# A fused gated-FFN, mixture-of-experts, adapter and quantised-FFN kernel: another order of weight staging in stage one, the gate's hidden layer as VectorE products, results moved out by ScalarE

## The chip, the cores and the metric

The kernel runs on one core of one Trainium2 chip. The metric is the device time of one execution in microseconds (us). The core has TensorE (matrix products, "PE"; its weight loads are "PEld"), VectorE ("DVE"), ScalarE ("ACT"), GpSimd ("POOL") and SyncE ("SP"), which here issues nearly all transfers. The engines run their own instruction streams in order and wait for each other on semaphores.

## The reference

Two layers over x of 8 batches x 256 tokens x 256 features. Only layer 0's first half is touched in its computation by the change; the rest decides what runs behind it.

```python
def _gated_ffn(x, wi0, wi1, wo):                       # D_MODEL 256, D_FF 1024
    return gelu(x @ wi0) * (x @ wi1) @ wo
# layer 0, conditioning
share_out  = _gated_ffn(x, sWi0, sWi1, sWo)            # the same weights for all batches
expert_out = _gated_ffn(x[b], Wi0[l[b]], Wi1[l[b]], Wo[l[b]])   # one expert per batch
gate_in = concatenate([expert_out[:, 0], share_out[:, 0]])      # token 0 of each batch, 512 wide
weights = softmax(relu(gate_in @ g0) @ g1)             # g0 512x256, g1 256x2
y = expert_out * w0 + share_out * w1
# layer 0, FFN: layernorm, router over 8 experts, top 2 of them, y + sum of their outputs
# layer 1, conditioning: per batch an adapter (256 -> 64 -> 256), residual, layernorm
# layer 1, FFN: per-tensor quantised linear 256 -> 1024, gelu, quantised linear 1024 -> 256, residual
```

## The kernel before

**Stages.** Stage one (to about 320 us) computes share_out, expert_out, the gate, the mix y, its layernorm and the router's logits, batch by batch. Then come the routing (tables of which token goes to which block), the mixture of experts (39 blocks of 128 rows, 350 to 548 us), the adapter and the quantised FFN (the "third stage" below, from about 582 us). They follow one another; each begins with data of the one before.

**Stage one, one round.** Batch i is one round of NP = 8 positions p. Positions 0 to 3 are the shared FFN (output S_out), 4 to 7 the expert's (output E_out). Weights and inputs are f32, split into two f16 parts (hi and lo), so each product is three f16 products. In position p TensorE runs `up` (24 products of 256 columns, L597 to L599), into PSUM banks that alternate; ScalarE takes GELU (L422), VectorE multiplies (`hid`, L530), ScalarE copies hid to f16 (L439), VectorE subtracts for the lo part (L540), and TensorE runs `down` (12 products, L618 to L621) two positions later (LAG = 2). So in a round TensorE's order is up(0), down(6 of the batch before), up(1), down(7 of the batch before), up(2), down(0), up(3), down(1), and so on. The up of a position waits for hid of two positions before. down(0) waits until E_out of the batch before has been moved out of PSUM, down(4) until S_out has; both moves (`evac`, L462) are VectorE's, in positions 2 and 5.

**Weights.** Per round Wi0, Wi1, Wo of the batch's expert and one expert's gate/up and down weights of the later stage are loaded into `stage` (two buffers of 1 MB: 0 holds Wi0, then Wo, then the down weights; 1 holds Wi1, then gate/up). Nine pieces (NCONV) are converted, hi by ScalarE (L435), lo by VectorE (L552): piece 0 and 1 are Wi1's halves, 2 and 3 Wi0's, 4 and 5 Wo's, 6 and 7 gate/up, 8 down. PIECES lists which piece falls into which position, [[0, 1], [2], [3], [4], [5], [6], [7], [8]]; the first round has PIECES_0. up(4) waits for four pieces. SyncE waits for a buffer's last conversion before it issues the next load; its order in a round is Wi1, Wi0, gate/up, Wo, the stores of the batch two before (residual_rows and xn_rows), the residual load, down weights.

**The gate, one round later.** For batch i-1, in round i: TensorE turns token 0's rows into four columns (`columns`, L630, behind down(0)); VectorE copies them to gT (slot 1, L468); TensorE multiplies each column with its part of g0 in f32 (`hidden`, L635, eight passes, behind down(1)); VectorE forms relu times g1, one row per output, on one partition (slot 2, L472); GpSimd the exponential (L386); VectorE the softmax (slot 3); TensorE spreads the two weights over the partitions (`weights`, L640); VectorE copies them, scales S_out (L484) and mixes (L486, slot 4, position 5), which sends y_done. Then GpSimd adds the residual (L390), VectorE takes statistics (slot 5) and normalises (slot 6), GpSimd applies gamma and beta (L399, L400), TensorE transposes (L648) and forms the router's logits (L655, behind `hidden`), after VectorE's copy of xnT (slot 7, L510). Behind the last round the last batch's gate runs alone, with `keep_warm` products (512 columns, results not used, L161) between its steps.

**Third stage.** TensorE computes f = 0 to 7 blocks of the hidden layer (L1523), ScalarE the GELU (L1427, list GELU), VectorE the largest absolute value (L1473); then the maximum is spread (L1506), the bias is added to PSUM by one-row products (`add_bias`, L1529, three per bank), VectorE and ScalarE quantise units (L1483, L1488, L1433), TensorE multiplies (L1551), and the results are scaled, added (L1500) and stored.

## Time and profile before

| | us |
|---|---|
| median of 3 runs | 639.29 |
| lowest, highest run | 633.54, 640.07 |
| profiled execution, its own time | 641.2 |
| span of its instructions | 639.3 |
| TensorE, VectorE, ScalarE, GpSimd busy | 586.3, 429.9, 282.4, 166.2 |
| stage one, first to last product of the layer | about 310 |

All rows come from one profiled execution. "Busy" of TensorE counts a product until its end in the pipeline, so products overlap in the record: one of 256 columns lasts 0.27 us, and the next starts 0.109 us after it at the full clock. The idle time in brackets is that of the engine before an instruction, and the name behind the arrow is what ended it.

### The profile page before, as it was taken

The numbers are of one execution on the slowest core, as the hardware profiler recorded it, in microseconds if no ns is written. First come the engines' busy times: TensorE is split into PE (matmuls) and PEld (weight loads), VectorE is DVE, ScalarE is ACT, GpSimd is POOL, SyncE is SP. The second block draws the span as 40 slices with busy tenths as digits, with TensorE's granted clock in tenths as the row PEclk, the third lists the DMA queues.
The fourth block names the chain that finished last, engine by engine and source line by source line (L and its number), as shares of the span: only waits on it lengthen the run. The fifth ranks groups of instructions, "written<-read, shape, count | busy, mean of one in ns | idle before, by whom it ended". The sixth has DMA issues, their size and how long they took to land. (4 is left out here: it accounts for less than half of the span.)

```text
span 639.3 us, 13074 instructions
## 1 busy us (share of the span) xinstructions
PE 586.3 (92%) x4275; PEld 429.3 (67%) x4276; DVE 429.9 (67%) x750; ACT 282.4 (44%) x412; POOL 166.2 (26%) x252
## 2 busy tenths in 40 slices
PE   7899989999999999999687899899999999896885
PEld 4687878878788888877346466566666665462354
DVE  2976996969698796969557244344444665498893
ACT  4755644645455454535010233233333334186852
POOL 1000121202012120302300355355555553560001
PEclk9999999999999999999977999899999999897958
DMA  7974164444535354451200236511111111710003
GB/s 254 307 233 162 34 203 144 151 162 158 170 86 185 123 197 130 149 180 49 66 1 0 65 89 184 201 57 57 57 57 57 57 58 34 238 34 0 1 1 131
DMA packets 51709, 72.33 MB, mean 113 GB/s; under 512 B 9125, under 2 KB 42277, under 8 KB 51686
## 3 DMA queue, kind: packets, MB, share of 16 engines
q1 hardware_dynamic: 47942, 61.79, 30.0%
q0 software_dynamic: 3744, 10.23, 4.9%
q8 instruction: 15, 0.25, 0.2%
q14 instruction: 8, 0.07, 0.0%
HBM read 60.60 MB, written 11.40 MB: 113 GB/s over the span
## 5 line engine op out<-in xcount | busy, mean ns | idle before, releaser
L597 PE MATMUL psum_half<-xt_area,ffn_area 128*128 (+1 forms) x512 | 139.6, 273 | 3.1 <-DVE ffn_area L552 1.7
L599 PE MATMUL psum_half<-xt_area,ffn_area 128*128 (+1 forms) x512 | 139.5, 273 | 0.0
L598 PE MATMUL psum_half<-xt_area,ffn_area 128*128 (+1 forms) x512 | 139.5, 273 | 0.0
L552 DVE SCALAR_TENSOR_TENSOR ffn_area<-stage,ffn_area 128x1024 f16<-128x1024 f32 x46 | 63.1, 1387 | 25.4 <-ACT ffn_area L435 25.4
L618 PE MATMUL psum_half<-ffn_area,hid_hl 128*128 128x256 f16 x256 | 69.9, 273 | 8.4 <-DVE E_out L462 6.9
L422 ACT ACTIVATE gelu_g<-psum_half 128x512 f32<-128x512 f32 x64 | 38.2, 596 | 86.0 <-PE psum_half L599 86.0
L621 PE MATMUL psum_half<-ffn_area,hid_hl 128*128 128x256 f16 x256 | 69.8, 273 | 0.0
L620 PE MATMUL psum_half<-ffn_area,hid_hl 128*128 128x256 f16 x256 | 69.8, 273 | 0.0
L1083 DVE SCALAR_TENSOR_TENSOR hid<-psum_half,xb_sb,gelu_g 128x512 f32<-128x512 f32 x39 | 29.3, 751 | 47.8 <-PE psum_half L1144 47.7
L530 DVE SCALAR_TENSOR_TENSOR hid<-psum_half,gelu_g 128x512 f32<-128x512 f32 x64 | 44.1, 689 | 24.7 <-ACT gelu_g L422 22.4
L1142 PE MATMUL psum_half<-moe_area,S_out 128*128 x156 | 59.1, 379 | 1.0 <-DVE S_out L1068 1.0
L1143 PE MATMUL psum_half<-moe_area,S_out 128*128 x156 | 59.1, 379 | 0.0
L1144 PE MATMUL psum_half<-moe_area,S_out 128*128 x156 | 59.1, 379 | 0.0
L990 POOL DMA_INDIRECT moe_rows<-ffn_area,xb_sb x39 | 39.7, 1018 | 70.5 <-DVE ffn_area L1076 61.3
L597 PEld LDWEIGHTS psum_half<-xt_area,ffn_area 128*128 128x128 f16 x512 | 50.6, 99 | 9.8 <-issue 2.3
L435 ACT ACTIVATE ffn_area<-stage 128x1024 f16<-128x1024 f32 x46 | 47.4, 1050 | 22.0 <-DMA stage<-in_Wo 19.7
L599 PEld LDWEIGHTS psum_half<-xt_area,ffn_area 128*128 128x128 f16 x512 | 50.1, 98 | 5.8
L598 PEld LDWEIGHTS psum_half<-xt_area,ffn_area 128*128 128x128 f16 x512 | 50.1, 98 | 5.7
L439 ACT ACTIVATE hid_hl<-hid 128x512 f16<-128x512 f32 x64 | 40.0, 625 | 30.8 <-DVE hid L530 22.5
L540 DVE TENSOR_TENSOR hid_hl<-hid,hid_hl 128x512 f16<-128x512 f32 x64 | 48.2, 754 | 2.4 <-ACT hid_hl L439 2.3
L386 POOL TENSOR_TENSOR tiny<-tiny 1x2 f32<-1x2 f32 x8 | 5.5, 692 | 169.6 <-DVE tiny L475 169.6
L1019 ACT ACTIVATE hid_hl<-psum_half 128x512 f16<-128x512 f32 x39 | 23.3, 597 | 55.2 <-PE psum_half L1152 55.2
(228 smaller groups left out, 1149.5 us busy)
## 6 DMA issues: line engine op xcount, KB each, us to landing
stage<-in_Wi SPq DMA_DIRECT2D x16, 1024.0 KB, 4.9
stage<-in_guT SPq DMA_DIRECT2D x8, 1024.0 KB, 4.9
stage<-in_Wo SPq DMA_DIRECT2D x7, 1024.0 KB, 5.9
stage<-in_dnT SPq DMA_DIRECT2D x8, 512.0 KB, 3.5
ffn_area<-moe_rows SPq DMA_DIRECT2D x16, 256.0 KB, 4.0
xb_sb<-in_x SPq DMA_DIRECT2D x8, 256.0 KB, 2.8
residual_rows<-xb_sb SPq DMA_DIRECT2D x8, 256.0 KB, 6.0
xn_rows<-XN SPq DMA_DIRECT2D x8, 256.0 KB, 6.2
```

Of the source, the lines that this page charges most:

```text
L435: nc.scalar.activation(hi, src, ACT.Copy, scale=scale).then_inc(conv_hi, 1)
L540: nc.vector.tensor_tensor(hid_hl[:, q, 1], hid[:, :, :], hid_hl[:, q, 0], ALU.subtract).then_inc(hl_done, 1)
L552: nc.vector.scalar_tensor_tensor(flat3(lo), src, scale, flat3(hi), ALU.mult, ALU.subtract).then_inc(conv_lo, 1)
L597: nc.tensor.matmul(o, wh[:, k, f], XTh[:, k, tok], start=(k == 0), stop=False)
L598: nc.tensor.matmul(o, wh[:, k, f], XTl[:, k, tok], start=False, stop=False)
L599: last = nc.tensor.matmul(o, wl[:, k, f], XTh[:, k, tok], start=False, stop=(k == KD - 1))
L618: nc.tensor.matmul(pD[:, t, 0:D], hh, woh[:, f, :], start=(p % PAIRS == 0 and c == 0), stop=False)
L620: nc.tensor.matmul(pD[:, t, 0:D], hh, wol[:, f, :], start=False, stop=False)
L621: last = nc.tensor.matmul(pD[:, t, 0:D], hl, woh[:, f, :], start=False, stop=(p % PAIRS == PAIRS - 1 and c == 1))
L1142: nc.tensor.matmul(bank[:, :], xgT[:, 0, k, :], wh, start=(k == 0), stop=False)
L1143: nc.tensor.matmul(bank[:, :], xgT[:, 1, k, :], wh, start=False, stop=False)
L1144: last = nc.tensor.matmul(bank[:, :], xgT[:, 0, k, :], wl, start=False, stop=(k == KD - 1))
```

## The change

It has these parts.

1. **Moves out of PSUM.** `evac` is a ScalarE copy with a scale (ACT.Copy), no longer VectorE's. It stands ahead of GELU in positions 2 (E_out) and 6 (S_out); both also wait for y_done of the batch that used the buffer before.
2. **Gate.** g1 is loaded to all 128 partitions (g1_all), gT's four columns are multiplied with g0's four parts on VectorE, one tensor_scalar and three scalar_tensor_tensor over 128x256, summed in gprod; TensorE then multiplies ones (128x128) with gprod in f32, which leaves the sum over partitions on all of them. The logits, the softmax and the weights are formed on all partitions, so the product `weights` goes. Slot 4 (scale and mix) moves from position 5 to the end of position 4.
3. **Staging.** The pieces' order is [[2, 3], [0], [1], [4], [5], [6], [7], [8]]; in the first round [[], [0, 1], [2, 3], [4], [5, 6], [8], [7], []]. up(4) waits for pieces 0 and 2 alone, up(6) for 1 and 3; down(4) for piece 4, down(6) for piece 5. Down weights have a place of their own: for batch 1 in the early area, from batch 2 on in the parts of xt_area of batches 0 and 1. SyncE's order in a round is Wo, down weights, stores, residual, gate/up, next Wi0, next Wi1.
4. **After stage one.** keep_warm products are added: two ahead of each of the adapter's last three transposes and four behind, ten in place of six ahead of the third stage's products, fourteen ahead of the wait for the last GELU, where the fourth add_bias moves behind the maximum. The GELU of f = 2 is split in two. GpSimd's bias_parts comes behind adapt_pool.

```diff
+        dn1_in = early[:, 6 * nw:8 * nw].rearrange("p (k n) -> p k n", k=KE)[:, :, 2 * D:3 * D]
+        dn_in = xt_area[:, :].bitcast(F32).rearrange("p (k n) -> p k n", k=KE)[:, :, 0:D]
...
-        PIECES = [[0, 1], [2], [3], [4], [5], [6], [7], [8]]
-        PIECES_0 = [[], [0, 1], [2, 3], [4], [5], [6], [7], [8]]
+        PIECES = [[2, 3], [0], [1], [4], [5], [6], [7], [8]]
+        PIECES_0 = [[], [0, 1], [2, 3], [4], [5, 6], [8], [7], []]
...
+        def converted(i, *us):
+            order = [u for part in pieces_of(i) for u in part]
+            return i * NCONV + max(order.index(u) for u in us) + 1
+...
                def wo_in(i):
                     e = expert_of(i)
+                    sp.wait_ge(conv_lo, converted(i, 2, 3))
                     sp.dma_start(stage[:, 0, :].rearrange("p (c d) -> p c d", c=FC),
                                  w_of(Wo, e).rearrange("e (c p) d -> p (e c) d", p=P)).then_inc(buf_in[0], 16)
+                def gu_in(i):
+                    sp.wait_ge(conv_lo, converted(i, 0, 1))
+                    sp.dma_start(in_k(1), guT[bass.ds(i, 1), :, :].rearrange("e (k p) f -> p (e k) f", p=P)
+                                 ).then_inc(buf_in[1], 16)
...
+                def next_wi(i):
+                    e = expert_of(i + 1)
+                    sp.wait_ge(conv_lo, converted(i, 4, 5))
+                    wi0_in(e)
+                    sp.wait_ge(conv_lo, converted(i, 6, 7))
+                    wi1_in(e)
...
-                sp.dma_start(g1_row, g1T.rearrange("(a j) d -> a j d", a=1)).then_inc(gate_in, 16)
+                sp.dma_start(g1_all, g1T.rearrange("j d -> (j d)").partition_broadcast(P).rearrange("p (j d) -> p j d", j=2)
+                             ).then_inc(gate_in, 16)
...
-                wi_in(1)
-                more_in(1)
-                load_down(1)
-                with sp.Fori(2, NB) as i:
-                    wi_in(i)
-                    more_in(i)
+                e = expert_of(1)
+                sp.wait_ge(conv_lo, converted(0, 8))
+                wi0_in(e)
+                sp.wait_ge(conv_lo, converted(0, 5, 7))
+                wi1_in(e)
+                down_in(1, dn1_in, dn_loaded)
+                wo_in(1)
+                gu_in(1)
+                next_wi(1)
...
+                def batch(i):
+                    wo_in(i)
+                    down_in(i, dn_in, dn_loaded)
                     store_xn(i - 2)
                     load_residual(i - 1)
-                    load_down(i)
+                    gu_in(i)
+                with sp.Fori(2, NB - 1) as i:
+                    batch(i)
+                    next_wi(i)
+                batch(NB - 1)
...
+                def evac(dst, count):
+                    act.wait_ge(dn_done, count)
+                    nc.scalar.activation(dst[:, :, :], pD[:, :, 0:D], ACT.Copy,
+                                         scale=1.0 / (SH * SW)).then_inc(ev_done, 1)
...
+                        if p == LAG and not first:
+                            if not (isinstance(i, int) and i == 1):
+                                act.wait_ge(y_done, i - 1)
+                            evac(E_out, i * NP)
+                        if p == PAIRS + LAG:
+                            if not first:
+                                act.wait_ge(y_done, i)
+                            evac(S_out, i * NP + PAIRS)
                         act.wait_ge(up_done, n + 1)
...
-                def evac(dst, count):
-                    dve.wait_ge(dn_done, count)
-                    nc.vector.tensor_scalar(dst[:, :, :], pD[:, :, 0:D], 1.0 / (SH * SW), None,
-                                            ALU.mult).then_inc(ev_done, 1)
...
                     if slot == 1:
                         dve.wait_ge(gt_done, g + 1)
-                        nc.vector.tensor_copy(gT, pR[:, 0:4]).then_inc(gTc_done, 1)
+                        lk(nc.vector.tensor_copy(gT, pR[:, 0:4]))
+                        lk(nc.vector.tensor_scalar(gprod, g0_sb[:, 0, :], gT[:, 0:1], None, ALU.mult))
+                        for c in range(1, 2 * KD):
+                            step = nc.vector.scalar_tensor_tensor(gprod, g0_sb[:, c, :], gT[:, c:c + 1], gprod,
+                                                                  ALU.mult, ALU.add)
+                            if c < 2 * KD - 1:
+                                lk(step)
+                        step.then_inc(gprod_done, 1)
...
-                        nc.vector.tensor_scalar(w2row, ex2, rs1, None, ALU.mult).then_inc(w_done, 1)
+                        lk(nc.vector.tensor_scalar(wbc, ex2, rs1, None, ALU.mult))
...
                     if slot == 4:
-                        dve.wait_ge(wb_done, g + 1)
-                        lk(nc.vector.tensor_copy(wbc, pR[:, 0:2]))
...
                     if p == PAIRS:
-                        pe.wait_ge(conv_lo, i * NCONV + 4)
+                        pe.wait_ge(conv_lo, converted(i, 0, 2))
+                    if p == PAIRS + 2:
+                        pe.wait_ge(conv_lo, converted(i, 1, 3))
...
                     if step == "hidden":
-                        pe.wait_ge(gTc_done, g + 1)
-                        for c in range(2 * KD):
-                            last = nc.tensor.matmul(pR[0:1, 0:D], gT[:, c:c + 1], g0_sb[:, c, :],
-                                                    start=(c == 0), stop=(c == 2 * KD - 1))
-                        last.then_inc(hg_done, 1)
-                    if step == "weights":
-                        pe.wait_ge(w_done, g + 1)
-                        nc.tensor.matmul(pR[:, 0:2], ones[0:1, :], w2row, start=True, stop=True).then_inc(wb_done, 1)
+                        pe.wait_ge(gprod_done, g + 1)
+                        nc.tensor.matmul(pR[:, 0:D], ones[:, :], gprod, start=True, stop=True).then_inc(hg_done, 1)
...
+                    if b >= NB - 3:
+                        keep_warm(pe, pL[1], 2)
...
+                if step == NB + 2:
+                    keep_warm(pe, pL[1], 4)
...
-        GELU = [(0, 0, 2), (1, 0, 2), (0, 2, 4), (1, 2, 4)] + [(f, 0, 4) for f in range(2, FC - 1)] + [
-            (FC - 1, 0, 2), (FC - 1, 2, 3), (FC - 1, 3, 4)]
+        GELU = [(0, 0, 2), (1, 0, 2), (0, 2, 4), (1, 2, 4)] + [(2, 0, 2), (2, 2, 4)] + [
+            (f, 0, 4) for f in range(3, FC - 1)] + [(FC - 1, 0, 2), (FC - 1, 2, 3), (FC - 1, 3, 4)]
...
-            keep_warm(pe, pL[1], 6)
+            keep_warm(pe, pL[1], 10)
...
-            for n in range(4):
+            for n in range(3):
                 add_bias(halves[0][:, n, :])
+            keep_warm(pe, pL[1], 14)
             pe.wait_ge(g_done, gelu_ready(FC - 1, 4))
             max_everywhere(pe, hmax, pR, ht_rdy, hd_dn)
+            add_bias(halves[0][:, 3, :])
```

## Rows read from the trace of the kernel before

**Rows 1.** Sums by stretch: stretch, length, busy us by engine (instructions), granted clock, DMA share.

```profile
core 0: us, PE busy (x) PEld busy (x) DVE busy (x) ACT busy (x) POOL busy (x), PEclk, DMA share, GB/s
9.30:319.90 310.60, 292.90 (x2539) 245.36 (x2538) 242.93 (x394) 154.15 (x211) 46.03 (x46) 1.00 0.48 157
...
606.70:620.20 13.50, 10.87 (x39) 5.58 (x39) 12.31 (x22) 6.07 (x7) 0.00 (x0) 0.50 0.00 0
```

**Rows 2.** Timeline of TensorE, one round: start us, us, instruction, shape, count, idle before.

```profile
202.10 0.28 PE L618 MATMUL psum_half<-ffn_area,hid_hl 128*128 128x256 f16 x1 [0.80 <-DVE E_out L462]
...
203.51 0.28 PE L630 MATMUL psum_half<-ident,E_out 1*128 1x1 f32 x2
...
207.88 1.89 PE L635 MATMUL psum_half<-g_sb,tiny 128*1 128x256 f32 x8
209.70 1.06 PE L655 MATMUL psum_half<-rw_sb,xnT 128*128 128x8 f32 x8
...
217.26 0.38 PE L640 MATMUL psum_half<-tiny,ones 1*128 1x2 f32 x2
217.57 0.28 PE L618 MATMUL psum_half<-ffn_area,hid_hl 128*128 128x256 f16 x1
...
240.03 0.28 PE L630 MATMUL psum_half<-ident,E_out 1*128 1x1 f32 x2
```

**Rows 3.** Groups by line: count, busy us, mean ns, idle before them, releasers.

```profile
L618 PE MATMUL psum_half<-ffn_area,hid_hl 128*128 128x256 f16 x256 | 69.9, 273 | 8.4 <-DVE E_out L462 6.9 <-DVE hid_hl L540 1.4 <-issue 0.2
...
L1252 ACT ACTIVATE ffn_area<-psum_half 128x512 f32<-128x512 f32 x8 | 4.8, 598 | 10.1 <-PE psum_half L1333 9.6
```

**Rows 4.** Timeline of VectorE in the same round.

```profile
194.62 3.69 DVE L552 SCALAR_TENSOR_TENSOR ffn_area<-stage,ffn_area 128x1024 f16<-128x1024 f32 x2 [0.26 <-ACT ffn_area L435]
...
201.36 0.68 DVE L462 TENSOR_SCALAR E_out<-psum_half 128x512 f32<-128x512 f32 x1
...
204.95 0.15 DVE L468 COPY tiny<-psum_half 128x4 f32<-128x4 f32 x1
...
213.00 0.41 DVE L472 SCALAR_TENSOR_TENSOR row<-psum_half,row 1x256 f32<-1x256 f32 x1
```

**Rows 5.** Timeline of ScalarE in the same round.

```profile
199.74 0.63 ACT L439 ACTIVATE hid_hl<-hid 128x512 f16<-128x512 f32 x1 [1.23 <-DVE hid L530]
...
210.16 1.06 ACT L435 ACTIVATE ffn_area<-stage 128x1024 f16<-128x1024 f32 x1 [2.89 <-DMA stage<-in_Wo]
```

**Rows 6.** The page's transfers: count, KB each, median us from issue to landing.

```profile
stage<-in_Wo SPq DMA_DIRECT2D x7, 1024.0 KB, 5.9
```

**Rows 7.** Timelines of TensorE and VectorE in the opening.

```profile
27.44 0.27 PE L597 MATMUL psum_half<-xt_area,ffn_area 128*128 128x256 f16 x1 [1.66 <-DVE ffn_area L552]
...
24.94 2.35 DVE L552 SCALAR_TENSOR_TENSOR ffn_area<-stage,ffn_area 128x1024 f16<-128x1024 f32 x2
```

**Rows 8.** Timeline of VectorE in the last gate.

```profile
308.46 0.41 DVE L472 SCALAR_TENSOR_TENSOR row<-psum_half,row 1x256 f32<-1x256 f32 x1 [1.12 <-PE psum_half L635]
...
312.33 0.75 DVE L486 SCALAR_TENSOR_TENSOR XN<-E_out,tiny,S_out 128x512 f32<-128x512 f32 x1
```

**Rows 9.** Timeline of GpSimd in the round and in the last gate.

```profile
214.37 0.69 POOL L386 TENSOR_TENSOR tiny<-tiny 1x2 f32<-1x2 f32 x1 [17.14 <-DVE tiny L475]
...
304.63 1.26 POOL L400 TENSOR_TENSOR XN<-XN,bet 128x512 f32<-128x512 f32 x1
```

**Rows 10.** Timelines of VectorE, TensorE and ScalarE in the third stage.

```profile
595.63 4.48 DVE L1473 TENSOR_REDUCE amax<-moe_area 128x1 f32<-128x2048 f32 x2 [1.60 <-ACT moe_area L1427]
...
610.05 1.03 PE L1529 MATMUL psum_half<-bet,ones_h 1*128 1x512 bf16 x2
...
624.64 2.00 ACT L1433 ACTIVATE ffn_area<-moe_area 128x1024 bf16<-128x1024 f32 x2 [0.71 <-DVE moe_area L1483]
...
628.90 4.17 DVE L1500 SCALAR_TENSOR_TENSOR moe_area<-psum_half,spread,stage 128x512 f32<-128x512 f32 x6 [3.63 <-PE psum_half L1551]
```

**Rows 11.** Timelines of VectorE and TensorE at the start of routing.

```profile
327.07 0.29 DVE L805 TENSOR_TENSOR stage<-stage 128x128 bf16<-128x128 f32 x1
...
330.37 0.22 PE L857 MATMUL psum_half<-stage,upper_h 128*128 128x128 bf16 x1
```

More of the change, by code:

```diff
@@ L333, in store_xn @@
                                  XN[:, :, :]).then_inc(xn_stored, 16)
[L334 to L335 removed]
+                gu_in(0)
+                sp.wait_ge(conv_lo, converted(0, 2, 3))
+                down_in(0, stage[:, 0, 0:KE * D].rearrange("p (k d) -> p k d", k=KE), buf_in[0])
                 for n in range(10, len(EARLY)):
@@ L425, in iteration @@
                             early(m)
-                        for u in (PIECES_0 if first else PIECES)[p]:
+                        for u in pieces_of(i)[p]:
                             src, hi, lo, scale, arrived, loads = conv_piece(u, i)
                             act.wait_ge(arrived, loads * 16)
-                            if u == 0 and not first:
+                            if u == 2 and not first:
                                 act.wait_ge(up_done, i * NP)
@@ L447, in _ @@
                     iteration(i)
+                act.wait_ge(y_done, NB - 1)
+                evac(E_out, NB * NP)
                 nc.scalar.activation(tiny[:, 52:53], ones[:, 0:1], ACT.Exp)
@@ L524, in iteration @@
                         q = p % 2
-                        if p == LAG and not first:
-                            evac(E_out, i * NP)
                         dve.wait_ge(gelu_done, n + 1)
@@ L534, in iteration @@
                             gate(3, i - 1, lk)
-                        if p == 5 and not first:
-                            gate(4, i - 1, lk)
                         def split():
@@ L542, in iteration @@
                         if p == PAIRS + 1:
-                            if not first:
-                                dve.wait_ge(y_done, i)
-                            evac(S_out, i * NP + PAIRS)
                             split()
@@ L548, in iteration @@
                             early(m)
-                        for u in (PIECES_0 if first else PIECES)[p]:
+                        for u in pieces_of(i)[p]:
                             src, hi, lo, scale, arrived, loads = conv_piece(u, i)
-                            dve.wait_ge(conv_hi, i * NCONV + u + 1)
+                            dve.wait_ge(conv_hi, converted(i, u))
                             nc.vector.scalar_tensor_tensor(flat3(lo), src, scale, flat3(hi),
@@ L555, in iteration @@
                             split()
+                        if p == 4 and not first:
+                            gate(4, i - 1, lk)
                         if not first:
@@ L665, in iteration @@
                         up(i, p)
-                        if p == 5 and not first:
-                            gate("weights", i - 1)
                         if p >= LAG:
@@ L696, in _ @@
                 gate("logits", NB - 2)
-                gate("weights", NB - 1)
                 keep_warm(pe, pG[1], 20)
```

75 lines of the change are left out of this document (34 added, 41 removed).

## The prediction

> **What bounds the kernel now.** I read the sums by stretch first [rows 1]. Stage one, from 9.3 to 319.9 us, is almost half of the span; in it TensorE is busy for 292.9 of 310.6 us with all of its clock granted (2.4 GHz), VectorE for 242.9 and ScalarE for 154.2. So stage one goes at TensorE's pace, and what TensorE issues or waits for is what counts. Its timeline shows one round (one batch) [rows 2]. The column transposes start at 203.51 and those of the next batch at 240.03: a round takes 36.52 us. Of that, 288 large products at 0.109 us from start to start make 31.4 us. The other 5.1 us are a stall ahead of the first down product (0.80 us of idle, 0.95 us by start times), the eight passes of the gate's hidden product (207.88 to 209.70, 1.82 us), the product that spreads the two weights (217.26 to 217.57, 0.31 us), and 2.0 us of columns, logits and router transposes. Seven rounds carry this. The groups by line sum the stall to 6.9 us in seven cases, all released by VectorE's move of E_out [rows 3].
>
> **The change, part by part.**
>
> *E_out and S_out moved out by ScalarE.* In the round shown VectorE starts this move at 201.36 [rows 4]: two weight conversions at the round's start took 3.69 us and pushed everything back. TensorE had been ready at about 201.3. ScalarE is done with its hidden copy at 199.74 + 0.63 = 200.37 [rows 5], and the new move is next in its order. A ScalarE copy of 128x512 out of PSUM takes 0.60 us [rows 3], so it ends at 201.0, before TensorE asks. I take the whole 6.9 us; the bounds are 0 (ScalarE late) and 8.0 (by start times). ScalarE has 18.1 us of work in a round; 1.2 us more don't fill it. VectorE loses two operations of 0.68 us a round.
>
> The S_out move was hidden and should stay so. It waits for the mix of the batch before (y_done), and the mix comes forward from position 5 to the end of position 4. I lay out the new round by the durations of this one, with its first up product at 0 (190.2 here): the mix ends near 26.0, ScalarE's move near 28.0, and TensorE asks at 28.8. That cover is 0.8 us; lost, each us costs 1 us a round.
>
> *The hidden product.* Eight passes of 0.22 us go. VectorE forms gprod in four operations over 128x256, and TensorE sums it over the partitions in one f32 product, two passes: 0.43 us, with the hand-over 0.5. The trace has no 128-column ones against 256 f32 columns; from below it is two of the eight passes (0.43), from above all eight (1.82). As it streams the same columns a pass I take 0.5, a saving of 1.3 us a round. VectorE's four are near its operation of 256 elements, 0.41 us [rows 4], with 0.04 us for each link: with the copy of gT 1.95 us. It reached this slot at 204.95; nothing ahead of it moves, so gprod is there at 206.9. TensorE asks at 207.88 less the stall of 0.95: 206.93, a tie. Behind gprod stands the copy of xnT, 128x512, 0.68 us as the move at 201.36, for which the logits wait: ready at 207.6, asked for at 207.4. I charge 0.25 us a round for both; the ends are 0 and 1.3 (a conversion of 1.2 us caught ahead of gprod).
>
> *The weights product* goes, 0.31 us and the turn-round: 0.35 us a round, and on VectorE the copy of wbc.
>
> *Weight staging.* ScalarE waits 2.89 us for Wo in the round [rows 5]. TensorE is idle nowhere behind it: the hidden and logits steps cover 2.7 us there. So the new order is worth nothing of its own, but it is needed, since this cover shrinks by 1.3 us. Wo is now issued after the two Wi0 conversions, near 8.2; it takes 5.9 us to land [rows 6] and is wanted at 16. The down weights and the stores go out right behind it. The residual waits for the stores, gate/up weights follow at about 16.4 and are wanted at 25.5; the next Wi0 and Wi1 at 24 and 32 are wanted at 37 and 41. Each has over 1.5 us to spare; a load that comes later than that costs its lateness once a round. The g1 load grows from 2 to 256 KB, in the opening, well before its use.
>
> *Opening.* TensorE is idle for 1.66 us before 27.44, waiting for the fourth converted piece [rows 7]; now it asks for three, and a piece is 1.17 us (half of the pair at 24.94). Worth 1.1 us.
>
> *The last gate* lies open, so its chain counts. Before, the first logit product starts at 308.46 and the mix at 312.33 [rows 8]. Now the columns end at 305.3 and gprod at 307.3, the copy of xnT at 308.0; hidden product, logits and power go on from there as before (to 310.7), and the weights product with its copy drops out (0.65 us): the mix starts at 311.2. Worth 1.1 us.
>
> *Weighed against a rule.* The pair of conversions that overlaps GpSimd's additions takes 3.69 us [rows 4]; a pair with GpSimd idle takes 2.35 us [rows 7]. In the round shown GpSimd is idle for the 17.14 us before 214.37 [rows 9], and gprod is made inside that: I charge nothing. The Trainium skill (GPSIMD Engine Reference, Specifications) says that GpSimd's SBUF interfaces are shared with VectorE, with contention for VectorE operations that have two SBUF inputs. The trace agrees by these two pairs, and gprod's sums are such operations. By that rule the last gate would pay, where the addition from 304.63 runs to 305.9 [rows 9]: about 0.4 us, 619.4 in place of 619.0.
>
> *Third stage.* The GELU of f = 2 is split. VectorE's reductions are the chain from 595.63, after 1.60 us of idle [rows 10]. With the halves taken early, the next reduction is ready with ScalarE's f = 3, about 597.3 and not 597.85: 0.5 us. The other edits are fillers for the clock. It was at 1.2 GHz for all of 606.7 to 620.2 [rows 1], so twelve bias products from 610.05 ran at 0.43 us [rows 10]. If the filler of 14 keeps 2.4 GHz, fifteen bias products take 3.3 us and TensorE keeps up with the quantisation: its last unit is there at 626.64, four products later the output starts, 627.25 and not 628.90 [rows 10], 1.65 us sooner. If it doesn't, fifteen at 0.43 us end 1.3 us later than twelve did. I take a gain of 0.8, leaning to the filler. The fillers in the adapter stage lie in idle time; the four more ahead of the third stage's first product cost nothing at 2.4 GHz and 1.7 us at 1.2 GHz: I take 0. The bias parts moved on GpSimd aren't asked for until their products: 0.
>
> **Sum.** 6.9 + 7 x 1.3 + 7 x 0.35 - 7 x 0.25 + 1.1 + 1.1 = 18.9 us in stage one, 1.3 us in the third stage: 20.2 us. From the profiled execution's 641.2 that leaves 621.0; that execution lies 1.9 us above the median of 639.3, so the forecast is **619 us**. The round becomes 36.52 - 0.95 - 1.3 - 0.35 + 0.25 = 34.2 us. VectorE has 28.6 us of work in one now, loses 1.5 and gains 1.7.
>
> **Rivals.**
>
> *A: VectorE late.* At 84% busy in the shorter round it misses its slot, gprod comes a conversion later, and TensorE waits 1.3 us a round more: 7 x 1.3 = 9 us, 628 us. For it: the tie above. Against it: VectorE's load hardly grows, and it has 5 us free in a round.
>
> *B: the clock falls out better.* At the start of routing the filler ran partly at 1.2 GHz; its last products delayed the first prefix product to 330.37, while the mask was ready at 327.36: 3.0 us [rows 11]. Without that and with the full 1.65 us at the end: 619 - 3.0 - 0.9 = 615. For it: the added fillers, and a run of before at 633.54. Against it: the rest of TensorE before routing grows, since the filler ahead of the last transposes starts sooner. The Trainium skill (TensorE: Matmul & The Clock Gate, What's actually happening) says that the throttled state is the default and that activity releases it; by that rule the added fillers bring this case.
>
> *C: slower.* ScalarE's S_out move waits for y_done with GELU and the hidden copy queued behind it. Up to 2.2 us of lateness of the mix (28.2 in the round) is covered, since the hidden copy ahead of the move ends at 27.4 anyway; beyond that each us costs TensorE 1 us a round. To eat the 20 us takes 2.9 us a round, the mix at 31.1; for 646 us, 1% slower, at 32.1. Nothing in the profile puts it there: the mix starts 0.5 us after its scaling in the last gate [rows 8] and would have to run 5 us late.
>
> *D: no change.* The wide product costs what the eight passes did, and gprod and the logits come 1.3 us late: 9.1 + 9.1 us of the sum are gone, 637 us.
>
> **How the numbers follow.** Forecast 0.64 (its own range 615 to 623), A 0.14, B 0.15, C 0.04, D 0.03. The low end is B (615) with the gate's new waits at 0 and the stall at its bound of 8.0: 615 - 1.75 - 1.1 = 612, and 1 us for the adapter stage's clock: 611. The high end is A. C and D are left out. A measurement of this kernel can tell 1% (6.4 us) from no change: faster 0.93, same 0.03, slower 0.04.
>
> **What would show it.** Columns to columns 34.2 us; no idle of TensorE released by a move of E_out; ScalarE's wait for Wo gone; two passes in the hidden step, with under 0.3 us of waiting for gprod; the last batch's mix about 19 us earlier than 312.33; 2.4 GHz after the last GELU. A wait of TensorE for gprod of over 1 us, any wait for S_out, or a conversion that waits for its load would make it wrong.

## The result and the profile after

| us | before | after |
|---|---|---|
| median | 637.08 (4 runs) | 617.00 (4 runs) |
| lowest, highest | 633.54, 640.07 | 615.00, 621.53 |
| profiled execution, its own time | 641.2 | 618.93 |
| span of its instructions | 639.3 | 616.9 |
| columns to columns, the middle rounds | 36.52 | 33.82 |

The ratio is 0.968 (95% interval 0.963 to 0.973): 20 us faster. Run again beside other kernels the changed kernel had a median of 613.58 us in 6 runs (e8 below); the ten runs together have 614.4 us.

The sums of three stretches of the kernel after (columns as in [rows 1]) answer [rows 1]. Stage one, then a stretch in the adapter stage, then the third stage's bias products and second layer:

```profile
9.30:298.20 288.90, 281.76 (x2477) 243.35 (x2475) 242.17 (x404) 160.07 (x227) 46.08 (x47) 0.99 0.50 169
525.30:542.20 16.90, 15.67 (x44) 9.17 (x43) 8.28 (x22) 4.65 (x9) 10.12 (x11) 0.50 0.47 151
591.40:606.20 14.80, 12.10 (x107) 9.92 (x106) 12.46 (x20) 10.06 (x11) 0.00 (x0) 1.00 0.00 1
```

Stage one is 22 us shorter, and TensorE is busy in 98% of it (94% before). VectorE's work is the same (242 us), so its share rose. The second stretch is new: 17 us at half of the clock among the adapter's products, where before had 3.4 us. In the third stretch the clock is whole; before it was half [rows 1].

TensorE's timeline of one round after, answering [rows 2]:

```profile
187.42 0.27 PE L658 MATMUL psum_half<-ffn_area,hid_hl 128*128 128x256 f16 x1
...
188.83 0.28 PE L670 MATMUL psum_half<-ident,E_out 1*128 1x1 f32 x2
...
193.10 0.69 PE L674 MATMUL psum_half<-row,ones 128*128 128x256 f32 x2
193.70 1.06 PE L689 MATMUL psum_half<-rw_sb,xnT 128*128 128x8 f32 x8
...
222.65 0.28 PE L670 MATMUL psum_half<-ident,E_out 1*128 1x1 f32 x2
```

The down product of 187.42 follows without idle (before 0.80 us). The hidden step takes from 193.10 to 193.70, 0.60 us for two passes (1.82 us for eight before), and no weights product follows. VectorE has gprod ready just in time (the rows answer [rows 4]):

```profile
190.95 0.15 DVE L505 COPY tiny<-psum_half 128x4 f32<-128x4 f32 x1
191.13 0.35 DVE L506 TENSOR_SCALAR row<-g_sb,tiny 128x256 f32<-128x256 f32 x1
191.52 1.52 DVE L508 SCALAR_TENSOR_TENSOR row<-g_sb,tiny,row 128x256 f32<-128x256 f32 x3
192.96 0.68 DVE L552 COPY xnT<-psum_half 128x512 f32<-128x512 f32 x1
```

From the copy of gT to the end of the sums, 2.05 us. The copy of xnT ends at 193.64, and the logits follow at 193.70.

### The profile page after: what moved, and what is told of

Same layout as the page of the kernel before. It is cut to its first block and busy times, and to the rows that moved or that the text cites. A ratio compares the mean times of both kernels' runs of the same rounds, so it can differ in the third digit from the quotient of the medians.

```text
span 616.9 us, 13081 instructions
## 1 busy us (share of the span) xinstructions
PE 575.3 (93%) x4239; PEld 426.1 (69%) x4240; DVE 428.3 (69%) x759; ACT 288.6 (47%) x429; POOL 166.2 (27%) x252
## 5 line engine op out<-in xcount | busy, mean ns | idle before, releaser
L570 DVE SCALAR_TENSOR_TENSOR hid<-psum_half,gelu_g 128x512 f32<-128x512 f32 x64 | 44.1, 688 | 19.0 <-ACT gelu_g L462 17.8
L163 PE MATMUL psum_half<-ones_h 128*128 128x512 bf16 x174 | 46.0, 422 | 6.4 <-POOL ones_h L407 4.1
L578 DVE TENSOR_TENSOR hid_hl<-hid,hid_hl 128x512 f16<-128x512 f32 x64 | 43.8, 684 | 6.3 <-ACT hid_hl L479 6.3
```

Source lines behind the costliest of these rows:

```text
L163: nc.tensor.matmul(bank.rearrange("p (a b) -> p a b", a=4), ones_h[:, :], moving, start=True, stop=True)
```

## The experiments

Three parts of the change act on stage one. M is the moves of E_out and S_out on ScalarE, G the new gate, S the order of the weight staging. Before is the kernel with none of them, and the table has the other seven combinations (the two waits of the up products for fewer pieces, worth 0.8 to 1.1 us once, stay in each). The round is that of the trace, from the third to the seventh start of the columns, divided by four; "behind" says which code ran after stage one.

| kernel | S | M | G | behind | round, us | median, us | before's median in that call |
|---|---|---|---|---|---|---|---|
| before | - | - | - | old | 36.52 | | 637 to 640 |
| e7_staging_only | yes | - | - | old | 36.52 | 635.7 | 640.1 |
| e5_move_only | - | yes | - | old | 35.57 | 629.5 | 640.1 |
| e6_gate_only | - | - | yes | old | 35.57 | 628.0 | 640.1 |
| e2_gate_old | yes | yes | - | new | 35.55 | 627.0 | 639.1 |
| e1_evac_vec | yes | - | yes | new | 34.27 | 617.4 | 639.1 |
| e3_staging_old | - | yes | yes | new | 37.71 | 640.1 | 639.1 |
| e12_s_move_vec | - | E_out only | yes | new | 35.54 | 629.9 | 637.6 |
| e4_tail_old | yes | yes | yes | old | 33.83 | 612.7 | 639.1 |
| after, e8_changed_again | yes | yes | yes | new | 33.82 | 617.0, 613.6 | 637.1, 637.2 |

### The moves back on VectorE

In VectorE's program, and out of ScalarE's:

```diff
+                if p == LAG and not first:
+                    evac(E_out, i * NP)
+                if p == PAIRS + 1:
+                    if not first:
+                        dve.wait_ge(y_done, i)
+                    evac(S_out, i * NP + PAIRS)
```

> The changed kernel with only the moves of E_out and S_out put back on VectorE (at the start of position 2 and in position 5, as before). Theory: the stall of TensorE ahead of the first down product of a round comes back, 0.95 us by start times in seven rounds, so the round goes from 33.82 to 34.8 us and the time from 617.0 to 623.7 us; the rows show TensorE idle ahead of the down product, released by VectorE's move of E_out. Rival 1 (VectorE is fuller in the shorter round, gprod stands behind the move and comes late as well): TensorE pays the stall and a wait for gprod, 0.7 us more a round, round 35.5 us, 628.6 us. Rival 2 (the stall was an accident of the old order of conversions, and the new staging alone would have taken it away): round within 0.2 us of 33.82, 617 to 618.5 us.

617.36 us (615.34 to 619.64), ratio 0.970 (0.963 to 0.977); round 34.27 us. The round lies between the theory (34.8 us) and Rival 2; the time is in Rival 2's range, but that stands on the 617.0 us of four runs, and e8's six gave 613.6 us. TensorE's timeline shows the wait, and what it swallows:

```profile
190.22 0.28 PE L654 MATMUL psum_half<-ffn_area,hid_hl 128*128 128x256 f16 x1 [0.54 <-DVE E_out L489]
191.63 0.28 PE L666 MATMUL psum_half<-ident,E_out 1*128 1x1 f32 x2
...
195.91 0.60 PE L670 MATMUL psum_half<-row,ones 128*128 128x256 f32 x2
196.34 0.95 PE L685 MATMUL psum_half<-rw_sb,xnT 128*128 128x8 f32 x8
```

The stall is 0.70 us by start times. But the logits now start 0.43 us after the hidden product and not 0.60 us after, since gprod and xnT are ready by then, and the logits' own step takes 0.82 us and not 0.92 us: the stall takes 0.27 us off what stands behind it. What is left in the round is 0.45 us, 3.1 us in seven. The two passes alone are so 0.22 and 0.21 us here, in e6 too, and the 0.17 us more of the changed kernel are waiting. Against the changed kernel's ten runs (614.4 us) e1 is 3.0 us slower.

### The old gate

```diff
-  nc.tensor.matmul(pR[:, 0:D], ones[:, :], gprod, start=True, stop=True)
+  for c in range(2 * KD):
+      nc.tensor.matmul(pR[0:1, 0:D], gT[:, c:c + 1], g0_sb[:, c, :], start=(c == 0), stop=(c == 2 * KD - 1))
```

With it gprod goes, the weights product and the copy of wbc come back, and the mix is in position 5.

> The changed kernel with only the gate layer put back: eight passes with a one-column weight for the hidden product, the weights spread by a product of TensorE, the mix in position 5. Theory: eight passes of 0.22 us for two of 0.30 us and the weights product of 0.35 us: 1.2 + 0.35 = 1.55 us more a round, round 35.4 us; seven rounds and 1.1 us in the last gate: 12 us, 629 us. Rival 1 (the forecast of stage one was 4 us too careful because TensorE's hidden step cost more than its passes): round 35.9 us, 632.5 us. Rival 2 (the gate's work on VectorE takes back part of what TensorE gains, so undoing it costs less): round 34.9 us or less, 625.5 us or less.

626.99 us (622.9 to 629.0), round 35.55 us: the theory (35.4 us, 629 us), with 1.73 us a round. TensorE's timeline has the two costs, the hidden product of 1.82 us to the next start and the weights product of 0.31 us; ahead of each stands a turn-round of 0.2 us in place of 0.109 us, which the changed kernel doesn't have. 1.82 - 0.60 + 0.31 + 0.18 is 1.71 us:

```profile
199.30 1.89 PE L673 MATMUL psum_half<-g_sb,tiny 128*1 128x256 f32 x8
201.12 1.06 PE L693 MATMUL psum_half<-rw_sb,xnT 128*128 128x8 f32 x8
...
208.67 0.38 PE L678 MATMUL psum_half<-tiny,ones 1*128 1x2 f32 x2
```

### The old order of the staging

```diff
-        PIECES = [[2, 3], [0], [1], [4], [5], [6], [7], [8]]
+        PIECES = [[0, 1], [2], [3], [4], [5], [6], [7], [8]]
```

With it SyncE's order is the old one, and the down weights are back in buffer 0 of `stage`.

> The changed kernel with only the order of the weight loads and conversions and the place of the down weights put back (the wait of the first up product of the second half stays on three pieces). Theory of the forecast: the order is worth nothing of itself, but ScalarE's wait for Wo (2.9 us a round before) was covered by the hidden and logits steps of TensorE, and that cover is 1.3 us shorter now; so without the new order TensorE waits up to 1.3 us a round, 9 us, 626 us, with idle of TensorE released by ScalarE's work behind the wait for Wo. Rival 1 (two positions of lag between up and down products cover it, the new order is worth nothing even now): round within 0.2 us of 33.82, 617 to 618.5 us. Rival 2 (the move of E_out in ScalarE's order now stands nearer to the wait and the transfer is longer than before): over 2 us a round, 631 us or more.

640.11 us (634.96 to 646.63, 10 runs), ratio to before 1.002 (0.997 to 1.007): with both other parts of the change in place, the whole gain is gone. Round 37.71 us, 1.2 us longer than before's. The forecast's theory (1.3 us a round) had a third of it. Rival 2 had the size ("over 2 us a round") but not the reason: TensorE doesn't wait for E_out, and Wo lands in 5.9 us as before. TensorE's groups over stage one, against [rows 3]:

```profile
L642 PE MATMUL psum_half<-ffn_area,hid_hl 128*128 128x256 f16 x256 | 71.6, 280 | 17.5 <-ACT S_out L427 12.8 <-issue 3.6 <-DVE hid_hl L562 1.1
```

TensorE waits for the move of S_out, 2.2 to 2.5 us by start times in each of six rounds. The chain behind it, from SyncE's, ScalarE's, VectorE's and TensorE's timelines of one round (columns at 202.57):

```profile
204.33 0.37 SPq L289 DMA_DIRECT2D stage<-in_Wo  x1
...
210.24 1.06 ACT L459 ACTIVATE ffn_area<-stage 128x1024 f16<-128x1024 f32 x1 [3.90 <-DMA stage<-in_Wo]
...
211.32 1.23 DVE L571 SCALAR_TENSOR_TENSOR ffn_area<-stage,ffn_area 128x1024 f16<-128x1024 f32 x1 [3.34 <-ACT ffn_area L459]
...
218.34 0.75 DVE L512 SCALAR_TENSOR_TENSOR XN<-E_out,tiny,S_out 128x512 f32<-128x512 f32 x1
...
220.34 0.58 ACT L427 ACTIVATE S_out<-psum_half 128x512 f32<-128x512 f32 x1
...
221.04 0.28 PE L642 MATMUL psum_half<-ffn_area,hid_hl 128*128 128x256 f16 x1 [2.05 <-ACT S_out L427]
```

Wo shares its buffer with Wi0, which in this order is converted last. So Wo is issued 1.76 us after the columns and not 4.31 us ahead of them as in the changed kernel (184.52 against 188.83). ScalarE stands 3.9 us in front of it with its hidden copy and GELU behind, VectorE 3.3 us behind ScalarE with the gate and the mix behind, and the S_out move starts 17.8 us after the columns instead of 15.0.

The idle has a second price. These are the sums of stretches of the same trace: two falls of the clock with the stretch at the full clock between them, then the first round with this wait (columns to columns) and the next:

```profile
221.50:224.90 3.40, 3.40 (x19) 2.42 (x17) 3.31 (x5) 1.48 (x2) 0.00 (x0) 0.51 0.00 0
224.90:259.10 34.20, 32.11 (x290) 28.18 (x289) 25.64 (x46) 17.00 (x26) 6.28 (x6) 1.00 0.50 161
259.10:262.50 3.40, 3.40 (x18) 2.36 (x17) 3.12 (x4) 1.63 (x3) 0.00 (x0) 0.50 0.00 0
...
91.00:127.19 36.19, 33.83 (x308) 29.89 (x307) 28.95 (x50) 18.68 (x28) 6.29 (x6) 1.00 0.49 157
127.19:164.89 37.70, 35.66 (x308) 30.74 (x307) 29.01 (x50) 18.62 (x28) 6.27 (x6) 0.95 0.46 146
```

In five of the six rounds the clock is at 1.2 GHz for 3.4 us, each time right behind the idle for S_out (2.02 to 2.27 us in the profile's brackets); some 16 products of 0.109 us take 0.213 us there, 1.6 us a round. The first of the six idles is the longest, 2.36 us, and no fall stands behind it: that round took 36.19 us, the next 37.70 us. So the fall's price is seen inside this trace too, but the length of the idle alone doesn't tell whether it comes.

The edit puts back three things at once: the order of the conversions, SyncE's order and the place of the down weights. Which of them is needed no run separates; that it is the load of Wo is read from the chain above.

### One part alone

The edits are the parts of the change itself, each put into the kernel before.

> The kernel before with one part of the change: ScalarE moves E_out and S_out (the two up-product waits of three and four pieces come with it, worth 1.1 us once). Theory from the runs so far: the stall of 0.95 us ahead of the first down product goes, but the move of S_out in ScalarE's order stands behind the wait for Wo (2.9 us a round) and behind the mix in position 5; TensorE waits about 1.3 us a round for it. Round about 36.9 us (before 36.55), 640 us, and rows show idle of TensorE released by ScalarE's S_out. Rival (the forecast's term stands alone): round 35.6 us, 631 us, no wait for S_out.

629.53 us (627.36 to 630.04), ratio 0.983 (0.977 to 0.990); round 35.57 us. The rival, that is the forecast's term: 0.95 us a round, no wait of TensorE for S_out. ScalarE does stand behind Wo and behind the mix (groups by line, stage one), but the old gate's passes keep TensorE busy until the move is done, and only just: the move ends at 215.12, and the down product that needs it starts at 215.24 behind an up product of 215.11, with no idle.

```profile
L462 ACT ACTIVATE ffn_area<-stage 128x1024 f16<-128x1024 f32 x46 | 47.5, 1051 | 30.7 <-DMA stage<-in_Wo 26.7 <-DMA stage<-in_Wi 3.7
L430 ACT ACTIVATE S_out<-psum_half 128x512 f32<-128x512 f32 x8 | 4.8, 596 | 5.8 <-DVE XN L510 5.8
...
214.52 0.60 ACT L430 ACTIVATE S_out<-psum_half 128x512 f32<-128x512 f32 x1 [0.85 <-DVE XN L510]
...
215.24 0.28 PE L640 MATMUL psum_half<-ffn_area,hid_hl 128*128 128x256 f16 x1
```

The move starts 17.3 us after the columns, in e3 17.8 us after them: with E_out's stall gone the cover that the forecast named is used up already with the old gate, and e12 below, which has the new gate too, has the same round (35.54 us).

> The kernel before with one part of the change: the gate layer as VectorE products with one wide product of TensorE (and the up-product waits, 1.1 us once). Both moves stay on VectorE. Theory from the runs so far: TensorE's gate work falls by 1.2 + 0.35 us a round, but that work covered the lateness of the conversion of Wo, and so the whole chain behind it: TensorE waits for S_out's move by VectorE about 1.8 us a round, round 36.8 us, and where the clock falls after that wait 1.5 us more; 638 to 648 us. Rival (the forecast's terms add up, 1.3 + 0.35 - 0.25 us a round, and 1.1 in the last gate): round 35.1 us, 627 us.

627.97 us (626.29 to 631.1), ratio 0.982 (0.976 to 0.988); round 35.57 us, between the two. TensorE waits twice a round now, for E_out as before and, new, for S_out:

```profile
199.01 0.28 PE L638 MATMUL psum_half<-ffn_area,hid_hl 128*128 128x256 f16 x1 [0.69 <-DVE E_out L473]
...
217.54 0.28 PE L638 MATMUL psum_half<-ffn_area,hid_hl 128*128 128x256 f16 x1 [0.96 <-DVE S_out L473]
```

By start times the second is 1.12 us. The new gate takes 1.73 us off a round where TensorE waits for neither move (e2); here the round is 0.95 us shorter, so almost half of it came back. The clock didn't fall in these rounds; it did once before them, for 3.4 us from 91.7, inside an idle of 2.99 us that ends with the down product at 92.13 (E_out's move).

> The kernel before with one part of the change: the new order of weight loads and conversions with the down weights in a place of their own (and the up-product waits). Theory from the runs so far: the gate put back cost 1.73 us a round and the moves put back 0.45 us, so 33.82 + 1.73 + 0.45 = 36.0 us a round, 0.55 us under before; with 1.1 us of the opening 5 us in all, 634 us; ScalarE's wait for Wo is gone and TensorE still waits for VectorE's move of E_out. Rival 1 (the forecast: the order is worth nothing of its own): round within 0.2 us of 36.55, 637 to 639 us. Rival 2 (the order alone takes the stall ahead of the down product away): 35.6 us, 631 us.

635.69 us (632.98 to 640.41), ratio 0.994 (0.990 to 0.998); round 36.52 us, the same as before to 0.01 us. The round is Rival 1's, the forecast's own claim; the time lies between the theory (634 us) and Rival 1's 637 to 639 us. ScalarE's wait for Wo (19.7 us in seven rounds before) is gone, and TensorE's groups still have 6.9 us released by VectorE's move of E_out. Up to the last columns the trace is 1.8 us shorter than before's, 0.8 us of it by the first columns.

### Where the move of S_out stands

From e3_staging_old, the first lines out of ScalarE's program, the second into VectorE's:

```diff
-                        if p == PAIRS + LAG:
-                            if not first:
-                                act.wait_ge(y_done, i)
-                            evac(S_out, i * NP + PAIRS)
+                        if p == PAIRS + 1:
+                            if not first:
+                                dve.wait_ge(y_done, i)
+                            evac(S_out, i * NP + PAIRS)
```

> e3_staging_old (old order of weight loads with both other parts of the change, 640 us) with only the move of S_out put back on VectorE in position 5, where e6_gate_only has it; E_out stays with ScalarE. Theory 1 (the load of Wo sets the round: it is issued behind the conversion of the weights that share its place, ScalarE waits for it, VectorE behind ScalarE, and the mix and the move of S_out stand behind that): the stall of 0.85 us that E_out's move takes away comes back whole in front of the down product that waits for S_out, which was 1.12 us in e6; idle there 1.7 to 2.0 us, round no shorter than e6's 35.56 us; if the clock falls behind an idle of that length as it did in e3 (3.4 us at 1.2 GHz in almost every round), 1.5 us more, 37.0 us and about 636 us in all. Rival (the place of S_out's move in ScalarE's order is the cause in e3): idle there 0.5 us or less, round 34.7 us, 620 us.

629.93 us (627.2 to 631.06), ratio 0.987 (0.983 to 0.992); round 35.54 us, that of e6 (35.57). Theory 1, without the fall of the clock that it left open. The E_out stall (0.85 us) is gone, the S_out wait has grown by 0.57 us, and the round is the same.

TensorE's timeline of a round, and the sums of a stretch over all of them:

```profile
197.25 0.28 PE L658 MATMUL psum_half<-ident,E_out 1*128 1x1 f32 x2
...
215.20 0.28 PE L646 MATMUL psum_half<-ffn_area,hid_hl 128*128 128x256 f16 x1 [1.52 <-DVE S_out L484]
```

```profile
91.00:294.00 203.00, 192.98 (x1738) 169.54 (x1736) 168.75 (x291) 102.84 (x147) 33.30 (x34) 1.00 0.47 150
```

The wait is 1.6 to 1.8 us by start times in six rounds (1.12 in e6), and the sums of the stretch over all six show the clock whole throughout. So of e3's 2.2 us a round over this kernel 0.55 us is the place in ScalarE's order, and 1.6 us the clock that falls with it.

### Behind stage one

e4 puts back the fillers, the GELU split, the order of the bias products and of GpSimd's bias parts.

> The changed kernel with everything behind stage one put back: no fillers in the adapter stage, 6 and not 10 fillers ahead of the third stage, none after its last GELU, fifteen bias products as before, the GELU of f = 2 in one piece, the bias parts ahead of the adapter stage on GpSimd. Theory: the third stage is longer by 0.5 us (GELU) and by 0.8 to 1.65 us where the clock falls after the last GELU; 618.3 us, and the stretch of the last hidden products' quantisation runs at 1.2 GHz again. Rival 1 (the fillers keep the clock for the whole third stage and the adapter stage): 4 us or more slower, 621 us. Rival 2 (the fillers of the adapter stage bring the clock down there, for 17 us in the profiled execution): 3 us or more faster, 614 us.

612.66 us (611.79 to 616.45), ratio 0.963 (0.955 to 0.970), 4 us under the changed kernel's first four runs: Rival 2 by the time. But the traces did not agree with it: e4's third stage is longer (52.9 us against 51.2 us), and e1, e2 and e3, which have the fillers, show no fall of the clock in the adapter stage. So both were run again, with two variants between them.

e11 is the changed kernel less these lines; e10 has also 6 and not 10 fillers ahead of the third stage, none after the last GELU and the fourth add_bias in its old place; e9 has also the GELU of f = 2 in one piece and bias_parts ahead of adapt_pool, and is e4 again.

```diff
-                    if b >= NB - 3:
-                        keep_warm(pe, pL[1], 2)
-                if step == NB + 2:
-                    keep_warm(pe, pL[1], 4)
```

> The changed kernel once more, word for word, beside three variants of everything behind stage one, on one chip. In e4_tail_old these edits put back gave 612.7 us against 617.0 us, although the third stage alone reads 52.9 us there and 51.2 us in the profile of the changed kernel. Theory: the 617.0 us came from where the clock fell (17 us at 1.2 GHz in the adapter stage, which cost 6 us in the one profile); the kernel's median over more runs is near 614.5 us, within 2 us of e9. Rival (the edits behind stage one cost time): 617 us again, and 4 us above e9.

> e4_tail_old once more, word for word: everything behind stage one as before. Theory (the difference was where the clock fell): 614 to 616 us. Rival (the edits behind stage one cost 4 us): 612.7 us again.

> The changed kernel without its fillers for the clock: none in the adapter stage, 6 instead of 10 ahead of the third stage's first product, none after the last GELU, the fourth bias product back in its place. The GELU of f = 2 stays in two pieces. Theory: 0.8 to 1.65 us slower in the third stage than with fillers, where the bias products run at 1.2 GHz (0.5 us instead of 0.38 us each), else as e8; third stage 52.5 us. Rival (the fillers are what costs 4 us): 612.5 us, under e9 by the 0.5 us of the GELU split.

> The changed kernel without the two groups of fillers in the adapter stage; those of the third stage stay. Theory: the adapter fillers lie in idle time and cost nothing, and the long fall of the clock in the adapter stage began at 525.3 us, ahead of them; equal to e8 within 1.5 us. Rival (the adapter fillers are what costs the time): 3 to 4 us under e8.

| kernel | median (lowest to highest), 6 runs | ratio to before, 95% | amax chain, us | second maximum to first output, us |
|---|---|---|---|---|
| e8, changed | 613.6 (611.7 to 616.8) | 0.963 (0.960 to 0.965) | 25.95 | 18.16 |
| e11, no adapter fillers | 615.6 (612.2 to 620.9) | 0.967 (0.964 to 0.971) | 26.25 | 18.15 |
| e10, no fillers | 614.6 (614.0 to 617.6) | 0.965 (0.962 to 0.968) | 26.14 | 19.31 |
| e9, all old | 615.1 (613.5 to 618.8) | 0.966 (0.963 to 0.969) | 26.61 | 19.04 |

The last two columns are from the traces: from the spread of the first maximum to VectorE's last reduction, and from there to the first output. The difference of e4 did not come again on one chip; e8 is 1.5 us under e9, with ranges that overlap. Of the changed kernel's first four executions one has a trace (618.93 us), and there the fall of the clock in the adapter stage cost 6 us; where the other three lost time isn't known. Pooled over both calls, ten runs each, the changed kernel and the one with the old code behind stage one have medians of 614.4 and 614.8 us, which can't be told apart. The traces' stretches can: from e9 to e8 the first is 0.66 us shorter and the second 0.9 us. The GELU split (with the bias parts) stands alone from e9 to e10, 0.47 us; the fillers do the rest, in the second stretch 0.9 us against e9 and 1.15 us against e10. Two bias products each, in e9 at 1.2 GHz and in e8 at 2.4 GHz:

```profile
584.31 1.06 PE L1560 MATMUL psum_half<-bet,ones_h 1*128 1x512 bf16 x2
```

```profile
583.94 0.59 PE L1564 MATMUL psum_half<-bet,ones_h 1*128 1x512 bf16 x2
```

Whether the adapter fillers do anything stays open: e11 is 2 us over e8, with intervals that overlap.

## Why the prediction was right, and where not

The time was 617.0 us, the forecast 619 us within 611 to 628, and the saving 20.1 us against 20.2 us. That it is so close is in part luck: stage one and what follows up to the adapter gave 8.5 us more than forecast, and the adapter stage, mostly by a fall of its clock, took 7 us back. By its steps:

**E_out's stall, 6.9 us.** Gone in the changed kernel, as said. Removed alone it is worth 0.95 us a round (e5), the forecast's number. But with the other two parts in place it is worth 0.45 us (e1), 3 us in all: the stall itself is 0.70 us there, and part of it lies over the wait for xnT. The term was right as the first thing taken away, wrong as the last.

**Hidden product, 0.5 us.** 0.60 us by start times, of which the two passes are 0.43 us (e1 and e6, where nothing is waited for), the lower bound to the 0.01, and 0.17 us the new waits. The eight passes and the weights product together gave 1.73 us a round (e2) where 1.3 + 0.35 - 0.25 = 1.4 was forecast: the charge of 0.25 us on top of the 0.5 was too high by 0.15, and the old steps cost more than reckoned by their turn-rounds (0.09 us each). The tie was real: gprod ends at 193.04 and TensorE's product starts at 193.10; xnT ends at 193.64 and the logits start at 193.70. So Rival A did not come, but it was near.

**Staging, 0, "but needed".** The first half is exact: alone it moves the round by 0.00 us (e7). The second half was a remark where a price was wanted. Beside the moves it is worth 0.0 us a round (e5 to e2), beside the gate 1.3 us (e6 to e1), beside both 3.9 us (e3 to after), and then 23 to 26.5 us in all (640.1 against 617.0 and 613.6), at least as much as the whole change gives. The forecast reckoned with cover that shrinks by 1.3 us, and put no price on it. In fact it shrinks by the whole 1.73 us that the gate takes off TensorE, and the stall of E_out was cover too (the wait is 1.12 us with it in e6 and 1.7 us without it in e12); behind most of the idles that result the clock falls. This is also Rival C's place (the S_out move on ScalarE, GELU behind it) with its price of 1 us a round for each us; what would have made the mix late was by the chain above the load of Wo, and the new order took it away. In the changed kernel no idle is released by S_out.

**Opening, 1.1 us.** The idle by start times went from 1.82 to 0.68 us: 1.1 us (the row answers [rows 7]).

```profile
26.59 0.27 PE L635 MATMUL psum_half<-xt_area,ffn_area 128*128 128x256 f16 x1 [0.52 <-DVE ffn_area L587]
```

**Last gate, 1.1 us.** From the columns to the mix it took 7.45 us and takes 6.88 us: 0.57 us. The forecast reckoned with the first logit product 0.45 us sooner behind the columns; it comes 3.54 us after them, before 3.58 us. VectorE's rows, answering [rows 8]:

```profile
283.43 0.55 DVE L506 TENSOR_SCALAR row<-g_sb,tiny 128x256 f32<-128x256 f32 x1
...
286.33 0.42 DVE L516 SCALAR_TENSOR_TENSOR row<-psum_half,row 128x256 f32<-128x256 f32 x1 [0.19 <-PE psum_half L674]
...
289.67 0.75 DVE L528 SCALAR_TENSOR_TENSOR XN<-E_out,tiny,S_out 128x512 f32<-128x512 f32 x1
```

The first of gprod's operations takes 0.55 us here, beside a GpSimd addition that runs from 282.57 to 283.83, and 0.35 us in the round with GpSimd idle. That is the overlap that was weighed ahead of the result, 0.2 us of the 0.4 us that it was given. It met another operation than was said: the slower one has one tensor input, and the three with two, which start at 284.02 behind the addition's end, take 1.52 us as in the round. The Trainium skill (GPSIMD Engine Reference, Specifications) names, beside VectorE operations with two SBUF inputs, those in a two-port perf mode, which the forecast left out; whether the slower one runs in that mode no row shows.

**Third stage, 1.3 us.** From e9 to e8 the traces give 0.66 + 0.9 us; the split was put at 0.5 (0.47 from e9 to e10) and the fillers at 0.8 (1.1 us, the rest). The filler did keep 2.4 GHz, and then TensorE waits for the last quantised unit, as forecast (timeline of TensorE after):

```profile
605.51 3.65 PE L1588 MATMUL psum_half<-XN,ffn_area 128*128 128x256 bf16 x32 [2.70 <-ACT ffn_area L1468]
```

From the second maximum to the first output it is 18.16 us, against 19.86 us in before's execution, the whole of the 1.65 us. The six other kernels without these fillers read 19.0 to 20.3 us there, the six others with them 18.15 to 19.5 us.

**Stage one as a whole.** 22.7 us to the last mix (312.33 to 289.67), forecast 18.9. Five middle rounds gave 2.75 us each and not 2.35 (2.0 us in all); the first two stalls of E_out were 1.3 and 1.7 us by start times and not 0.95, a wait of 0.6 us for GpSimd's XN in the first round went, and the last round gave 2.0 us and not 1.4. Less the 0.5 us of the last gate that is the difference.

**Rival B, the clock, came, but in both directions.** The first prefix product starts at 304.74, 0.28 us after the mask (before 3.0 us, [rows 11]): 2.7 us more. In the same execution the 17 us at half clock in the adapter stage cost 6 us. From the last mix to the adapter's first product it is 234.9 us in place of 239.6 (before has 6.8 us at 1.2 GHz from 337.0, after none there), from there to the third stage's first hidden product 41.1 us in place of 34.2, and the third stage is 51.2 us in place of 53.1. So the profiled execution (618.93 us, forecast 621.0) is a stage one 3.8 us better than forecast, routing and experts 4.7 us better and an adapter stage 7 us worse, of which the fall of the clock is 6 (e8 has 34.9 us there). e8's execution, without that fall, took 613.4 us, near Rival B's 615.

## What to carry to other kernels

Terms read from one trace hold for one edit at a time: where an edit is costed at nothing because something covers it, write down what is left of the cover after all the others, and try the change without that one edit. Here two edits of 10 and 12 us gave nothing together until the order of staging was changed too, which issues one load 6 us sooner. A load that shares its buffer with something converted late can set the whole round, though no row of TensorE names it; look for a wait on a transfer on an engine that is never the bound. And a difference of 4 us between two medians of four runs did not come again with six runs each; the stage lengths in the traces showed it to be doubtful first.

## What the runs showed of the hardware

- TensorE's clock took an idle of 1.7 us once a round (e12, granted clock 1.00 over 203 us, busy 95%) but in e3 idles of 2.0 to 2.3 us were followed in five rounds by 3.4 us at 1.2 GHz, which costs 1.6 us. Length alone doesn't decide: the longest idle of e3, 2.36 us, had no fall behind it (granted clock 1.00 from 91.00 to 127.19), and one of 2.99 us in e6 had.
- The clock also fell where TensorE was busy: 17 us at 1.2 GHz in the adapter stage in one execution of the changed kernel (busy for 15.67 of 16.90 us at that clock); in the other profiled executions no more than 7 us lie between the adapter's first and last product (e12, 6.8 us).
- An f32 product of 128 columns' weights against 256 columns took 0.43 us from its start to the next product's where nothing was waited for (e1, e6), 0.22 and 0.21 us in its two passes, and 0.60 us where its operand came just in time (after). With one column of weights eight passes took 1.82 us, 0.23 us each: the pass costs the same.
- A transfer of 1 MB (Wo) took 6.4 us to land with the down weights and two stores behind it, and 5.9 us before [rows 6].
